# First attention of a two-layer hybrid: preparation steps two units behind their source, users of the shared banks six units apart

## What was changed

The table of slots is rewritten. A tile starts three slots sooner (of the first four: six, six, two and three) and its steps stand further apart; its transposes of q and k come 14 slots behind its start instead of 11. The transposes of z and the output projection get separate tables, with a distance of up to six slots instead of two. The statistics of batches 1 to 3 move (first slot `NU * b - 32` instead of `NU * b - 29`). Within a slot, ACT takes the sums and scales q and k sooner, PE transposes q and k ahead of x, and DVE normalises sums ahead of its fourth power. Four waits on readers of the shared banks are added.

```diff
@@ -190,12 +190,13 @@
         diagonals = [sum(units[v % NU][5] for v in range(u)) for u in range(NUNIT + 1)]
 
         BEHIND = 3
-        tile_at = [-16, -13, -9, -5] + [NU * b + d for b in range(1, NB) for d in (-23, -17, -11, -5)]
-        AT_NORM, AT_TURN, AT_X, AT_PROJECT, AT_ROTATE, AT_ADD, AT_CENTRE, AT_SQUARE, AT_VAR, AT_STD, AT_DIVIDE, AT_QKT, \
-            AT_READ = range(13)
-        out_at = [NU * b + d for b in range(NB) for d in ((15, 18, 30, 33) if b < NB - 1 else (15, 18, 30, 31))]
-        stats_at = [None] + [NU * (b - 1) - 5 for b in range(1, NB)]
-        SLOTS = range(tile_at[0], out_at[-1] + 4)
+        tile_at = [-22, -19, -11, -8] + [NU * b + d for b in range(1, NB) for d in (-26, -20, -14, -8)]
+        AT_NORM, AT_TURN, AT_X, AT_PROJECT, AT_ROTATE, AT_ADD, AT_CENTRE, AT_SQUARE = 0, 2, 3, 6, 7, 7, 8, 9
+        AT_VAR, AT_STD, AT_DIVIDE, AT_QKT, AT_READ = 10, 11, 12, 14, 15
+        out_at = [NU * b + d for b in range(NB) for d in ((20, 26, 32, 38) if b < NB - 1 else (20, 22, 30, 31))]
+        y_at = [NU * b + d for b in range(NB) for d in ((26, 32, 38, 44) if b < NB - 1 else (23, 25, 32, 33))]
+        stats_at = [None] + [NU * b - 32 for b in range(1, NB)]
+        SLOTS = range(tile_at[0], y_at[-1] + 1)
 
         def tiles(slot, at):
 
@@ -204,10 +205,6 @@
         def sums(slot, lag):
 
             return [c for c in range(NB * NC) if last_unit[c] + lag == slot]
-
-        def outs(slot, lag):
-
-            return [m for m in range(NT) if out_at[m] + lag == slot]
 
         def wait_fourth(eng, u):
 
@@ -349,12 +346,14 @@
             batch_std(0)
             act.wait_ge(const_in, 32)
             for slot in SLOTS:
+                for c in sums(slot, BEHIND + 1):
+                    take_sum(c)
                 if 0 <= slot < NUNIT:
                     square(slot)
                 if 0 <= slot - 1 < NUNIT and by_act[slot - 1]:
                     fourth(slot - 1)
-                for c in sums(slot, BEHIND + 1):
-                    take_sum(c)
+                for t in tiles(slot, AT_READ):
+                    scale_and_bias(t)
                 for t in tiles(slot, AT_X):
                     transposed_x(t)
                 for t in tiles(slot, AT_ROTATE):
@@ -363,9 +362,7 @@
                     squares(t)
                 for t in tiles(slot, AT_STD):
                     deviation(t)
-                for t in tiles(slot, AT_READ):
-                    scale_and_bias(t)
-                for m in outs(slot, 0):
+                for m in [m for m in range(NT) if out_at[m] == slot]:
                     transposed_z(m)
                 for b in range(1, NB):
                     if slot == stats_at[b] + 4:
@@ -381,6 +378,7 @@
             def turn_x(t):
 
                 pe.wait_ge(xn_ready, t + 1)
+                wait(pe, xT_ready, issued["xT"])
                 wait(pe, v_ready, issued["v"])
                 wait(pe, zT_ready, issued["zT"])
                 for c in range(2):
@@ -401,6 +399,8 @@
 
             def project_v(t):
 
+                wait(pe, xT_ready, issued["xT"])
+                wait(pe, v_ready, issued["v"])
                 wait(pe, zT_ready, issued["zT"])
                 for c in range(2):
                     mm = pe.matmul(p_v, xT[:, t % 2, c, :], wqkv[:, c, QK:], start=(c == 0), stop=(c == 1))
@@ -411,6 +411,7 @@
 
                 pe.wait_ge(normed, t + 1)
                 wait(pe, rot_parts, issued["qk"])
+                wait(pe, qkT_ready, issued["qkT"])
                 wait(pe, x_added, issued["y"])
                 for c in range(4):
                     mm = pe.transpose(p_qk[:, c * P:(c + 1) * P], qk[:, t % TJ, c * P:(c + 1) * P], ident)
@@ -486,6 +487,8 @@
                     weigh(slot - BEHIND)
                 for c in sums(slot, BEHIND + 2):
                     turn_out(c)
+                for t in tiles(slot, AT_QKT):
+                    turn_qk(t)
                 for t in tiles(slot, AT_TURN):
                     turn_x(t)
                 for t in tiles(slot, AT_PROJECT):
@@ -493,11 +496,9 @@
                         pe.wait_ge(w_in, 16)
                     project_qk(t)
                     project_v(t)
-                for t in tiles(slot, AT_QKT):
-                    turn_qk(t)
-                for m in outs(slot, 0):
+                for m in [m for m in range(NT) if out_at[m] == slot]:
                     turn_z(m)
-                for m in outs(slot, 2):
+                for m in [m for m in range(NT) if y_at[m] == slot]:
                     if m == 0:
                         pe.wait_ge(wo_in, 16)
                     project_out(m)
@@ -624,13 +625,13 @@
             batch_rstd(0)
             v.wait_ge(const_in, 32)
             for slot in SLOTS:
+                for c in sums(slot, BEHIND + 2):
+                    normalise(c)
                 if 0 <= slot < NUNIT and not by_act[slot]:
                     fourth(slot)
-                for c in sums(slot, BEHIND + 2):
-                    normalise(c)
                 for t in tiles(slot, AT_ROTATE):
                     rotate(t)
-                for m in outs(slot, 2):
+                for m in [m for m in range(NT) if y_at[m] == slot]:
                     add_out(m)
                 for t in tiles(slot, AT_NORM):
                     standardise(t)
```

## The program it belongs to

```python
x = x + attn_a(layernorm(x))
# attn_a, with scale and bias of q and k's own layernorm over the 16 columns of a head
q, k, v = split(x @ w_qkv)
q, k = layernorm(rope(q)), layernorm(rope(k))
a = tril((q @ k.T) ** 4)
out = (a / a.sum(-1)) @ v @ w_out
```

## Where the time went without the edit

| | before |
|---|---|
| median of 3 runs | 1498.09 us (1497.14 to 1498.48) |
| profiled execution: time / span | 1499.99 us / 1497.9 us |
| PE busy | 1061.3 us (71%) |
| DVE busy | 741.4 us (49%) |
| ACT busy | 533.9 us (36%) |
| POOL busy | 432.9 us (29%) |
| first 400 us (attention a): PE busy | 324.17 us |
| first 400 us: DVE, ACT, POOL busy | 185.52, 172.22, 69.39 us |

### One profiled run, no edit

The page is one execution under the profiler, slowest core; times in us unless marked ns, Lnnn a source line. Parts: engine busy times, 40 slices in busy tenths (PEclk is TensorE's granted clock), DMA queues, the critical chain, the costliest instruction groups (busy, mean ns, idle before and its releaser), DMA issues. The chain is left out here.

```text
span 1497.9 us, 23596 instructions
## 1 busy us (share of the span) xinstructions
PE 1061.3 (71%) x6812; PEld 714.8 (48%) x6812; DVE 741.4 (49%) x2162; ACT 533.9 (36%) x991; POOL 432.9 (29%) x475
## 2 busy tenths in 40 slices
PE   5688788889750649999046886969875316599970
PEld 2344444444350328888024463635534303488860
DVE  5536455352248425555667154372724473255546
ACT  2345353354330004454031643616343300255530
POOL 1212112120106725666140110102000177165650
PEclk9667785575655769999578898989977557799985
DMA  8000000000022434443500000000003035344427
GB/s 326 1 1 1 1 1 0 1 1 1 29 93 86 171 128 144 145 150 102 224 29 1 4 1 3 2 3 0 0 4 121 17 120 185 103 146 145 151 67 273
DMA packets 64593, 111.57 MB, mean 74 GB/s; under 512 B 13059, under 2 KB 51155, under 8 KB 63965
## 3 DMA queue, kind: packets, MB, share of 16 engines
q1 hardware_dynamic: 49128, 76.14, 15.2%
q0 software_dynamic: 15360, 34.13, 6.5%
HBM read 64.91 MB, written 53.68 MB: 79 GB/s over the span
## 5 line engine op out<-in xcount | busy, mean ns | idle before, releaser
L453 PE MATMUL ps<-qT_a_sb,kT_a_sb 32*128 32x256 f32 (+1 forms) x768 | 136.8, 492 | 7.8 <-ACT kT_a_sb L336 7.1
L284 ACT ACTIVATE s_a_sb<-ps 128x1024 f32<-128x1024 f32 x96 | 84.7, 882 | 160.2 <-PE ps L453 160.2
L602 DVE TENSOR_TENSOR pr_a_sb<-s_a_sb 128x1024 f32<-128x1024 f32 x64 | 67.3, 1052 | 139.2 <-POOL s_a_sb L247 135.9
L247 POOL TENSOR_SCALAR_AFFINE_SELECT s_a_sb<-s_a_sb 128x512 f32<-128x512 f32 x64 | 47.0, 735 | 299.6 <-ACT s_a_sb L284 299.6
L1423 POOL DMA_INDIRECT results<-rows_mix_b_sb,toi_mix_b_sb x96 | 94.7, 986 | 89.4 <-ACT rows_mix_b_sb L1370 69.8
L1423 POOL DMA_INDIRECT results<-rows_mix_a_sb,toi_mix_a_sb x96 | 94.1, 981 | 89.1 <-ACT rows_mix_a_sb L1370 69.5
L453 PEld LDWEIGHTS ps<-qT_a_sb,kT_a_sb 32*128 32x128 f32 x768 | 85.3, 257 | 56.8 <-issue 40.4
L914 ACT ACTIVATE pr_b_sb<-ps 128x1024 f32<-128x1024 f32 x96 | 84.1, 881 | 63.5 <-PE ps L1034 50.9
L1133 DVE TENSOR_REDUCE nm_b_sb<-ps 128x2 f32<-128x256 f32 (+3 forms) x128 | 94.1, 811 | 1.1 <-PE ps L1009 1.1
L1323 PE MATMUL ps<-Wgu_sb,xT_mix_b_sb 128*128 x384 | 92.6, 385 | 0.0
L1323 PE MATMUL ps<-Wgu_sb,xT_mix_a_sb 128*128 x384 | 92.0, 383 | 0.0
(11 more groups left out here) (350 smaller groups left out, 2294.2 us busy)
## 6 DMA issues: line engine op xcount, KB each, us to landing
xs_mix_a_sb<-dispatched SPq DMA_DIRECT2D x96, 132.0 KB
xs_mix_b_sb<-dispatched SPq DMA_DIRECT2D x96, 132.0 KB
Wgu_sb<-gate_up SPq DMA_DIRECT2D x1, 8448.0 KB, 27.2
dispatched<-dummy_mix_a_sb SPq DMA_DIRECT2D x33, 132.0 KB, 1.7
dispatched<-dummy_mix_b_sb SPq DMA_DIRECT2D x33, 132.0 KB, 1.7
Wd_mix_a_sb<-down SPq DMA_DIRECT2D x1, 4224.0 KB, 13.1
Wd_mix_b_sb<-down SPq DMA_DIRECT2D x1, 4224.0 KB, 12.7
xT_all_mix_a_sb<-results SPq DMA_DIRECT2D x8, 512.0 KB, 5.9
```

The source lines that it names most:

```text
L284: act.activation(s2[:, u % 3, :, 0:w], scores[u % 2][:, :, 0:w], ACT.Square).then_inc(s_read, 1)
L453: mm = pe.matmul(scores[u % 2][:, i, 0:w], kT[r:r + 32, b % 2, chunk, i % 2, mt * P:(mt + 1) * P], qT[r:r + 32, b % 2, chunk, qc * 256 + o ...
L602: v.tensor_tensor(pr[:, u % 3, :, 0:w], s, s, ALU.mult).then_inc(pD_ready, 1)
```

## Timing with the edit

The edit saved 5.0% of the run time.

| | before | after |
|---|---|---|
| median of 4 runs | 1497.62 us (1496.58 to 1498.48) | 1421.49 us (1416.75 to 1430.02) |
| ratio | | 0.9498, 95% interval 0.9443 to 0.9554 |
| profiled execution: time / span | 1499.99 / 1497.9 us | 1426.15 / 1424.1 us |

What follows compares the result with a forecast made beforehand. In-order TensorE, stopped by late VectorE steps and then slowed by a low clock, was taken to set the attention's pace. Three batches at 28 us plus some 20 us, about 100, less a quarter: 75 us saved, 1423 us (1392 to 1466).

Steps and rivals of the forecast that it cites:

- TensorE stops twice per tile of 128 tokens for a step that VectorE finishes too late: First attention: in-order TensorE waits 27.1 us for normalised q and k, 8.6 us for standardised x.
- at least two units between most steps and their sources, so most of these stops should shrink below a microsecond: Attention's preparation: wider distances, and shared-bank users two units apart, were to shrink most TensorE stops, with no work added.
- the distances in the tables bring the gain: Attention schedule: the new slot distances bring the gain; with the old in-slot order, 1415 to 1432 us was expected.
- 28 us for each of three batches and 20 us for the last, less a quarter: Attention: savings of about 100 us as upper bound, reduced by a quarter to 75 us.
- The 64 us of a batch: Attention batch: about 480 matmuls at 7.5 per us, the full-clock rate, take 64 us in place of 92.5.
- The quarter: Attention: deducted because VectorE must deliver 46 us per batch in two thirds of the time, causing new stops; leaves 75 us.
- the start and the stages behind keep their length: Outside the attention: the start-up and the stages behind it should keep their length.
- The way to the other side: Attention: stops move to other pairs, fourth powers late, clock nearly always 1.2 GHz, 1512 us; slower by over 0.2%: 0.07.

Runs made afterwards that it cites:

- a variant of the change with seven stops of 2.86 to 4.95 us: Kernel after, output projections of batches 0 to 2 three slots behind their transpose instead of six: 1473.08 us; with those stops filled, 1459.56 us.

## Looking back

### Why the prediction was right, and where its steps were off

The forecast was 1423 us, the kernel took 1421.49 us. The mechanism was right: shorter stops, and with them more time at the high clock. That the number came within 1.5 us is luck, since four runs of the same kernel lie between 1416.75 and 1430.02 us and the terms of the sum missed by up to 5 us in both directions.

**The main cause.** TensorE stopped for other engines at fixed places in each batch, and behind 11 of the 12 stops of over 2 us in the kernel before its clock stood at 1.2 GHz for long (a stop of 2.47 us was followed by about 17 us of it). The change shortens the stops, so more of the attention runs at 2.4 GHz: the granted clock of the attention rose from 0.68 to 0.82, and of the 74.7 us that it became shorter, 51.1 us are the same matmuls executing faster and 23.6 us are idle time that went away. That the stop causes the low clock is shown by two runs that filled stops with unread matmuls: the kernel before went from 1499.96 to 1472.47 us by added work, and a variant of the change with seven stops of 2.86 to 4.95 us went from 1473.08 to 1459.56 us, while the clock of its attention rose from 0.74 to 0.80.

The Trainium skill, "TensorE: Matmul & The Clock Gate", section "What's actually happening", describes a gate with the low rate as its default, which matmul activity releases. These runs agree on the two levels and on what holds the higher one: a unit's scores of 256 columns took 1.13 us or 2.08 us and nothing lasting in between, and with stops filled by matmuls without use the granted clock of the attention was 0.84 instead of 0.68. That the low level is the default no run here was made to show.

**Step: TensorE stops twice per tile of 128 tokens for a step that VectorE finishes too late.** Right for the kernel before as to the cause, too high as to the count: the 27.1 us and 8.6 us are 11 and 7 stops for 16 tiles, about one per tile. With the old preparation distances put back, and the new order within a slot and the spread outputs kept, the kernel took 1510.86 us, and the stop ahead of the transposes of q and k was back at 3.4 to 3.6 us time after time, and 7.1 us once.

**Step: at least two units between most steps and their sources, so most of these stops should shrink below a microsecond.** Wrong in part. In the tables only the three steps that TensorE takes itself stand two or three slots behind their source; the others stand one slot behind it or in the same slot. The stops ahead of the transposes of x did go, from 7.8 to 0.3 us within the attention. Those ahead of the transposes of q and k went from 27.1 to 16.0 us in total; ten are left, only two of them under a microsecond, the longest 2.8 us, and the 20 us that hold one of 2.11 us had a clock of 0.74. VectorE now delivers the normalised q and k in time (113.84 us in the case looked at), but at 115.64 us it is only just done with reading the next tile's projection out of the same bank, and TensorE starts at 115.74 us. Two slots of distance are not enough where the division, a fourth power and a rotation stand in VectorE's queue one behind the other, behind a wait of 2.67 us for GpSimd's mask of a diagonal block.

**Step: the distances in the tables bring the gain.** This was the gap in the argument, which never priced the order within a slot. The change with the old order took 1461.68 us, so with the new tables the order is worth 40 us; output projections one slot behind a q/k projection cost 52 us (1473.08 us). With both undone the kernel took 1493.94 us beside 1499.43 us, 0.4% less; it still has its output projections in a worse place than the kernel before, so what the distances bring on the old output table was not measured. The order and the spread outputs without the distances were 0.8% slower than before. So no part carried the gain of 76 us by itself in the combinations that were run: without the distances nothing of it was left, without the spread of the output projections 27 us, without the order 38 us. The spread outputs alone, the order alone, and the four added waits were not run by themselves. That engines work in order is the reason where it was looked at: in the run with the old order ScalarE had the transposed q and k ready to scale, but stood 2.76 us before squares that waited for VectorE, and the output projection waited 3.46 us for the bank. In the new tables the scaling of one tile and the squares of the next fall into the same slot, in the old ones they did not, so the new distances need the new order. The orders of the three engines were only undone together, so their shares are not known. The Trainium skill, "TensorE: Matmul & The Clock Gate", section "Architectural detail: the array is 16× 32×32, not 1× 128×128", calls the queues of ScalarE and VectorE strict first-in first-out; the trace of that run agrees with it for ScalarE.

**Step: 28 us for each of three batches and 20 us for the last, less a quarter.** The sum held, its terms less so. Measured from the stop of one batch's third tile to that of the next, the four stretches became shorter by 16, 17, 25 and 16 us, 74.7 us together, where the reduced terms were 21, 21, 21 and 15 (78 us, rounded to 75). The third batch gained most, because it had taken 99.4 us (from 223.54 to 322.91 us) and not the 92.5 us of the one looked at. The 64 us of a batch came from about 480 matmuls; the window over the attention has 1872 entries, 468 a batch, or 62 us at the same rate. A batch takes 74 to 75 us in the middle of the attention, 10 us above the forecast's 64 us for the full clock. The quarter was taken off by judgement, for new stops and low-clock stretches; what it stands for in the kernel after is 36.3 us in which TensorE was idle within the attention and a clock of 0.82.

**Step: the start and the stages behind keep their length.** Right: 0.9 us later first scores, and 1091.9 us behind the attention in both kernels.

**The way to the other side** that was named, stops moving to other pairs with the clock low nearly all the time and 1512 us, did not come. Without the preparation distances the kernel took 1510.86 us, close to that number but by another way: the stops were at the same pair as before, the transposes of q and k behind VectorE, and the clock of the attention was 0.67 beside the 0.68 of the kernel before. Stops that move to other pairs were seen with the old order within a slot, at the output projection and at the weighing of the values, and cost 40 us of the gain.

### What to carry to other kernels

On an in-order TensorE with a fixed schedule, count a stop by the clock that follows it, not by its length: compare the matmuls per microsecond at either granted level, and list all classes of stops, since what is worth 5% as a whole can be worth 0.4% with two of its three parts undone. When the distances of a table change, look again at which steps of one engine now fall into the same slot, since their order within it then counts (40 us here). The distance of a step has to be reckoned from the queue of the engine that feeds it, with everything that stands ahead of it in its slot, and equally from the last reader of the memory bank that it writes. To find out what low clock costs before rescheduling anything, put unread matmuls into the stops and time that. It need not give all of it: here it gave 27 us where the new schedule gave 76, as other waits grew.

### What was not expected

The low clock behind a stop can last far longer than the stop. In the kernel before, a unit's scores of 256 columns, ahead of the stop of 2.47 us that ends at 131.01 and behind it:

```profile
126.46 1.13 PE L453 MATMUL ps<-qT_a_sb,kT_a_sb 32*128 32x256 f32 x8
...
134.21 2.08 PE L453 MATMUL ps<-qT_a_sb,kT_a_sb 32*128 32x256 f32 x8
...
149.87 1.13 PE L453 MATMUL ps<-qT_a_sb,kT_a_sb 32*128 32x256 f32 x8
```

The low level lasted from 131 to about 148 us, with one further stop of 1.39 us in it. The length of a stop doesn't decide it alone: after the change a stop of 1.91 us at 191.15 us left the clock at 1.00 (four transposes in 0.63 us), one of 2.11 us at 207.62 us did not (1.08 us), and behind one of only 1.33 us at 265.24 us the low level lasted until about 292 us, with one further stop of 1.15 us in it. What else decides it stays open. That sensitivity may be why the runs of the changed kernel spread over 13 us, where those of the kernel before spread over 2 us beside them and over 7 us beside the experiments; no run here was made to show it.

Extra matmuls, 50 of 128x256 in the kernel before, made it 27 us faster.
